# Recurrent stage of a two-layer gated network: a third buffer for the rows of M and of decay

**Trace summary.** How to read it: one execution, slowest core, us unless ns; L and a number is a source line. 1 busy time by engine, 2 the same in 40 slices (tenths; PEclk the granted TensorE clock), 3 DMA queues, 4 the chain that set the end, 5 groups by cost and what they waited for, 6 DMA issues and landing times. The chain is left out here.

```text
span 1876.9 us, 33554 instructions
## 1 busy us (share of the span) xinstructions
PE 1638.4 (87%) x10250; PEld 1297.7 (69%) x10251; DVE 1263.7 (67%) x2844; ACT 945.9 (50%) x2069; POOL 911.9 (49%) x1048
## 2 busy tenths in 40 slices
PE   5476639999969999999999999999999928999990
PEld 3376627777747777777777777777777717888870
DVE  5556846666657787887878878788887753344435
ACT  2244436666646666666666666666666622222210
POOL 2023344444336666676776766766767541222220
PEclk9787759999989999999999999999999968999995
DMA  6355124444452222222321222313222041222218
GB/s 234 87 136 107 51 93 155 166 148 160 148 169 79 74 85 74 79 85 86 93 88 55 96 82 91 105 54 96 85 82 74 22 159 62 69 71 67 73 56 271
DMA packets 115905, 190.83 MB, mean 102 GB/s; under 512 B 13313, under 2 KB 57473, under 8 KB 113473
## 3 DMA queue, kind: packets, MB, share of 16 engines
q1 hardware_dynamic: 104496, 167.29, 29.0%
q0 software_dynamic: 6480, 17.74, 2.5%
q10 hardware_dynamic: 4800, 4.20, 0.7%
HBM read 130.22 MB, written 58.89 MB: 101 GB/s over the span
## 5 line engine op out<-in xcount | busy, mean ns | idle before, releaser
L1871 POOL TENSOR_SCALAR xnT<-xnT,at_inverse_sums 128x512 f32<-128x512 f32 x512 | 346.9, 692 | 297.6 <-DVE at_inverse_sums L1738 296.7
L1522 PE MATMUL at_turned<-ident,xnT 128*128 128x128 f32 x2048 | 272.5, 274 | 2.6 <-POOL xnT L1871 1.9
L1522 PEld LDWEIGHTS at_turned<-ident,xnT 128*128 128x128 f32 x2048 | 236.4, 140 | 51.0 <-POOL xnT L1871 18.0
L1669 ACT ACTIVATE xnT<-at_scores_b,at_neg_max 128x512 f32<-128x512 f32 x256 | 176.7, 690 | 184.3 <-DVE at_neg_max L1744 182.7
L1744 DVE TENSOR_REDUCE at_neg_max<-at_scores_b 128x1 f32<-128x512 f32 x256 | 175.1, 684 | 21.0 <-PE at_scores_b L1514 19.1
L1669 ACT ACTIVATE xnT<-at_scores_a,at_neg_max 128x512 f32<-128x512 f32 x256 | 175.4, 685 | 0.1
L1744 DVE TENSOR_REDUCE at_neg_max<-at_scores_a 128x1 f32<-128x512 f32 x256 | 174.3, 681 | 0.2 <-PE at_scores_a L1514 0.2
L2387 POOL DMA_INDIRECT expert_result<-ex_y,ex_result_numbers x71 | 68.1, 959 | 215.7 <-DVE ex_result_numbers L2493 162.8
L1885 POOL TENSOR_TENSOR at_k_lo_twice<-at_k_raw,at_k_hi_twice 128x512 fp32r<-128x512 f32 x128 | 161.0, 1280 | 3.0 <-POOL rt_rows L2110 2.3
L2468 ACT ACTIVATE ex_hidden<-ex_h_psum 128x512 f32<-128x512 f32 x71 | 42.4, 597 | 206.0 <-PE ex_h_psum L2418 206.0
L1545 PE MATMUL at_out<-at_w,at_o_T 128*128 128x256 f32 x512 | 134.5, 385 | 8.6 <-DVE x_res L1759 7.9
(11 more groups left out here) (305 smaller groups left out, 3840.6 us busy)
## 6 DMA issues: line engine op xcount, KB each, us to landing
at_k_raw<-k_rows SPq DMA_DIRECT2D x256, 128.0 KB, 2.7
v_rows<-bn_v_out SPq DMA_DIRECT2D x32, 512.0 KB, 2.8
k_rows<-bn_k_out SPq DMA_DIRECT2D x32, 512.0 KB, 2.9
at_w_q<-wq_halves SPq DMA_DIRECT2D x64, 256.0 KB, 2.9
at_v<-v_rows SPq DMA_DIRECT2D x16, 1024.0 KB, 5.0
ex_rows<-expert_in SPq DMA_DIRECT2D x72, 128.5 KB, 2.0
gate_raw_weights<-M_rows SPq DMA_DIRECT2D x16, 512.0 KB, 6.3
x_res<-in_x SPq DMA_DIRECT2D x8, 512.0 KB, 5.2
```

Source lines behind the costliest of these rows:

```text
L1522: last = pe.transpose(tp[hd][:, j, :], pr[:, m, hd, j * P:(j + 1) * P], k.ident[:])
L1669: act.activation(pr[:, m, hd, :], bank[:], ACT.Exp, bias=nmax[:, m, hd:hd + 1], accum_out=sums[:, m, hd:hd + 1]).then_inc(exped, 1)
L1871: pool.tensor_scalar(pr[:, m, hd, :], pr[:, m, hd, :], rinv[:, m, hd:hd + 1], 1.0, ALU.mult, ALU.mult).then_inc(normed, 1)
```

**Starting point.**

| what | us |
|---|---|
| time, median of 3 runs | 1880.04 (1877.23 to 1882.49) |
| the profiled execution's own time | 1878.68 |
| its span | 1876.9 |
| busy: PE / DVE / ACT / POOL | 1638.4 / 1263.7 / 945.9 / 911.9 |
| recurrent stage: first M request, last use of a decay row by `q_decayed` | 80.3, 215.0 |
| `weigh` of unit 0, of unit 15 | 94.7, 225.2 |

**Computes.**

```
log_fg = log_sigmoid(fg);  cs = cumsum(log_fg)                 # gates: one value for each position and head
log_D  = (cs[:, None] - cs[None, :]  where causal, else -inf) + ig
m      = max(log_D, axis=-1);  D = exp(log_D - m)
C      = (q @ k.T / sqrt(64)) * D
h      = C @ v / (max(|sum(C)|, exp(-m)) + 1e-6)
out    = layernorm(h, per head) * scale                        # x = x + tanh(g) * out
```

**Change tried.** M and decay rows get a third buffer each, with a semaphore for each buffer. Unit 2's rows are requested ahead of the loop, and in the loop the request for unit n waits until unit n - 3 has been read. The requests for the k rows (`load_kn`) keep their places and their waits, ahead of the requests of the same n. Elsewhere some semaphores are merged to make room: one counts both the router's weights and the first expert weights (`gw_w1_in`), and `numbered` is folded into `made`.

```diff
-        mb = gi.space[:, 0, :].rearrange("p (u r s) -> p u r s", u=2, r=2)
+        NM = 3
+        mb = [gi.space[:, 0, 2 * S * u:2 * S * (u + 1)].rearrange("p (r s) -> p r s", r=2) for u in range(2)]
+        mb.append(sb("M_third", [P, 2, S])[:])
...
-        fb = sb("decay", [P, 2, S])
+        fb = sb("decay", [P, NM, S])
...
-        m_in, f_in = [sem("m_in0"), sem("m_in1")], [sem("f_in0"), sem("f_in1")]
+        m_in, f_in = [sem(f"m_in{u}") for u in range(NM)], [sem(f"f_in{u}") for u in range(NM)]
...
                     load_m(n)
                 for n in range(2):
                     load_f(n)
+                load_m(2)
+                load_f(2)
                 sp.wait_ge(kw_done, 1)
                 load_kn(sp, 2)
                 for n in range(2, NU):
...
                     if n % HP == 0 and b < B:
                         sp.wait_ge(kw_done, b - 1)
                         load_kn(sp, b)
-                    sp.wait_ge(d_exp, n - 1)
-                    load_m(n)
-                    sp.wait_ge(st_done, n - 1)
-                    load_f(n)
+                    if n >= NM:
+                        sp.wait_ge(d_exp, n - NM + 1)
+                        load_m(n)
+                        sp.wait_ge(st_done, n - NM + 1)
+                        load_f(n)
...
                 def q_decayed(n):
                     b, c, u = n // HP, n % HP, n % 2
-                    dve.wait_ge(f_in[u], 32 * (n // 2 + 1))
+                    w = n % NM
+                    dve.wait_ge(f_in[w], 32 * (n // NM + 1))
...
-                                             in1=fb[:, u, P:S], op0=ALU.mult, op1=ALU.mult)
+                                             in1=fb[:, w, P:S], op0=ALU.mult, op1=ALU.mult)
...
-                                pe.wait_ge(rt.gw_in, 16)
+                                pe.wait_ge(rt.gw_w1_in, 48)
...
-        self.pool.tensor_scalar(number, number, float(by), 1.0, ALU.add, ALU.mult).then_inc(self.rt.numbered, 1)
-        self.pool.wait_ge(self.rt.numbered, self.rt.numbers)
+        self.pool.tensor_scalar(number, number, float(by), 1.0, ALU.add, ALU.mult).then_inc(self.rt.made, 1)
+        self.pool.wait_ge(self.rt.made, MADE + 1 + self.rt.numbers)
```

More of the change, by code:

```diff
@@ L352, in load_m @@
                 def load_m(n):
-                    b, c, u = n // HP, n % HP, n % 2
+                    b, c, u = n // HP, n % HP, n % NM
                     src = m_d[HP * c:HP * c + 2, b:b + 1, :].rearrange("r a s -> a r s").broadcast_to([P, 2, S])
-                    sp.dma_start(mb[:, u, :, :], src).then_inc(m_in[u], 16)
+                    sp.dma_start(mb[u], src).then_inc(m_in[u], 16)
                 def load_f(n):
-                    b, c, u = n // HP, n % HP, n % 2
+                    b, c, u = n // HP, n % HP, n % NM
                     for r in range(2):
@@ L452, in mask @@
                 def mask(n):
-                    u = n % 2
-                    pool.wait_ge(m_in[u], 16 * (n // 2 + 1))
+                    u = n % NM
+                    pool.wait_ge(m_in[u], 16 * (n // NM + 1))
                     stand_alone(pool, k)
-                    at = mb[:, u, :, :].rearrange("p r (j s) -> p (r j) s", j=NT)
+                    at = mb[u].rearrange("p r (j s) -> p (r j) s", j=NT)
                     pool.affine_select(out=at, in_=at, compare_op=ALU.is_ge, fill=huge, base=0,
@@ L483, in decay @@
                         for j in range(NT):
-                            last = act.activation(dt[:, u, r, j * P:(j + 1) * P], mb[:, u, r, j * P:(j + 1) * P], ACT.Exp,
+                            last = act.activation(dt[:, u, r, j * P:(j + 1) * P], mb[n % NM][:, r, j * P:(j + 1) * P], ACT.Exp,
                                                   bias=acol[:, j, HP * c + r, b:b + 1], scale=-1.0)
@@ L549, in states @@
                     dve.wait_ge(ds_done, n + 1)
+                    w = n % NM
                     if n < 2:
-                        dve.wait_ge(f_in[u], 32)
+                        dve.wait_ge(f_in[w], 32)
                     step(dve.tensor_copy(st[:, u, 0, :], dsp[:, 0:2 * VW]))
@@ L554, in states @@
                         new = dve.scalar_tensor_tensor(out=st[:, u, j, :], in0=st[:, u, j - 1, :],
-                                                       scalar=fb[:, u, P * (j + 1) - 1:P * (j + 1)],
+                                                       scalar=fb[:, w, P * (j + 1) - 1:P * (j + 1)],
                                                        in1=dsp[:, 2 * VW * j:2 * VW * (j + 1)],
@@ L1452, in before @@
                 def before():
-                    sp.dma_start(rt.gw[:], d["gate_w"].rearrange("(c p) e -> p c e", p=P)).then_inc(rt.gw_in, 16)
+                    sp.dma_start(rt.gw[:], d["gate_w"].rearrange("(c p) e -> p c e", p=P)).then_inc(rt.gw_w1_in, 16)
                     load_wq(0)
@@ L1478, in body @@
                             sp.dma_start(rt.w1_lo[:, b, :, :].bitcast(F32),
-                                         d["w1"][b].rearrange("(c p) n -> p c n", p=P)).then_inc(rt.w1_in, 16)
+                                         d["w1"][b].rearrange("(c p) n -> p c n", p=P)).then_inc(rt.gw_w1_in, 16)
                         if p == GP_ and not last:
@@ L1483, in body @@
                             load_v(b + 1, 0)
-                batches(sp, before, body, lambda: sp.wait_ge(rt.w1_in, 16 * NE))
+                batches(sp, before, body, lambda: sp.wait_ge(rt.gw_w1_in, 16 * (NE + 1)))
             @block.tensor
@@ L1952, in __init__ @@
         self.w1_lo = sb("w1_lo", [P, NE, DC, FE], F32R)
-        self.w1_in = sem("w1_in")
         self.xT = sb("rows_T", [P, DC, S])
@@ L1977, in __init__ @@
         self.turned, self.copied, self.logits, self.ranked = sem("turned"), sem("copied"), sem("logits"), sem("ranked")
-        self.rows_ready, self.numbered, self.made, self.gw_in = sem("rows_ready"), sem("numbered"), sem("made"), sem("gw_in")
+        self.rows_ready, self.made, self.gw_w1_in = sem("rows_ready"), sem("made"), sem("gw_w1_in")
         self.first_out, self.second_out = sem("first_out"), sem("second_out")
@@ L2245, in copy_rows_T @@
                         act.activation(rt.xT[:, c, :], tp[c][:], ACT.Copy).then_inc(rt.copied, 1)
-                act.wait_ge(rt.w1_in, 16 * NE)
+                act.wait_ge(rt.gw_w1_in, 16 * (NE + 1))
                 for e in range(NE):
```

**After the run.** Change in run time: -0.2%.

The changed kernel takes 1876.51 us (median of 12 runs, 1872.12 to 1879.43), the kernel before beside it 1880.22 us. The ratio is 0.998, 95% interval 0.997 to 0.9989: a gain of 3.7 us, between about 2 and 6. The forecast was 1877.5.

A forecast was written before the change was run, and what follows sets the result against it. VectorE sets the recurrent stage's pace, waiting for decay rows held up mid-stage by the k request in SyncE's order. Only the start gains: 1.93 us plus some 0.6 of 4.20, so 1880.0 - 2.5 = 1877.5 us, range 1873.0 to 1882.0.

The forecast's parts named there:

- a third buffer changes nothing for units 4, 6, 8 and 10: Middle of the recurrent stage: the k request ahead in SyncE's order, not buffers, holds M and decay back; no gain.
- only the start gains: Start of the recurrent stage: waits for decay rows of units 2 and 3 shrink, at most 6.1 us, estimate 2.5 us.
- The sum: Gain at units 2 and 3: the 1.93 us wait whole and some 0.6 of the 4.20 us, 2.5 us.
- the return: Unit 2, stage start: part of the 4.20 us decay wait returns as a TensorE wait, some 0.6 us won.
- The way to a slower kernel: Stage start: unit 2's early 768 KB share the DMA engines, up to 5.8 us later, 1885.8 us; slower 0.06.
- the later units inherit the gain: Recurrent stage after the start: every later unit keeps the estimated 2.5 us gained at units 2 and 3.

**Why the prediction was right, with one term too small.**

The main cause. The stage works on 16 units, and for each one SyncE requests two broadcast tensors, M and decay. In most of the stage they came late not for want of a buffer but because SyncE issues its requests in program order, and the request for the k rows, ahead of them, waits for VectorE to finish weighing an older batch of k. SyncE spent 56.4 us of the stage in that wait before the change and 52.5 us after it. With a third buffer for the k rows, so that the request waits for the weighing one batch further back, that wait fell to 4.0 us and the changed kernel from 1876.5 to 1856.1 us, with the k request in the same place and the same bytes. With the k request put behind M and decay it took 1854.4 us, and with that move but only two buffers of M and decay 1857.5 us. The change itself, in the middle of the stage, loosened waits that were over already, and gained 3.7 us (ratio 0.998, 0.997 to 0.9989) by unit 2's rows, which the third buffer lets it request ahead of the loop.

Step by step:

- The prediction said that a third buffer changes nothing for units 4, 6, 8 and 10, since the k request and not a buffer holds their rows up. That held. VectorE's waits for these units' decay rows sum to 25.8 us against 24.6 before, the k request ahead of unit 8's rows left 0.03 us after the weighing of k had ended, unit 8's M was requested 21.7 us after its buffer was free, and the eight units from 3 to 11 took 78.1 us against 77.8 before. With the looser waits in the loop but without the early request the ratio was 0.9993 (0.9984 to 1.0002). That kernel has the merged semaphores too, which the prediction counted at nothing.
- It said that only the start gains. That held. The early request of unit 2 without the looser waits gave 0.9978 (0.9969 to 0.9987), the same as the whole change.
- The sum was too small: 2.5 us predicted, 3.7 measured. The times alone do not part the two (the interval is about 2 to 6 us); the trace does. VectorE had waited 4.20 us for the decay rows of unit 2 and 1.93 us for those of unit 3. The sum counted the second whole and only 0.6 of the first, since most of the first was to come back as a wait for TensorE. The trace after shows that return: the copy of unit 2's state products waits 2.53 us, where it had waited for nothing (2.54 with the early request alone). So 1.7 of the 4.20 us were won, not 0.6, and of the 1.93 us 1.6. The term that was mis-sized is the return: 3.6 assumed, 2.53 measured.
- The way to a slower kernel, that unit 2's early 768 KB delay the first units, did not come about: VectorE's first wait for decay rows was 8.87 us, before 10.06, and the multiplication by D of unit 0 starts 14.1 us behind the first M request, before 14.4.
- It said that the later units inherit the gain. They do: 3.8 us ahead at unit 3, 3.5 at unit 11.

The DMA page of the Trainium skill (DMA: Bandwidth & Descriptors, section Rules for kernel authors) advises to issue a DMA early, compute, and wait for it late, so that its fixed setup cost overlaps with the work. The runs agree, as the early request of unit 2's rows won 3.7 us. They also show what bounds an early issue in this kernel: a request left no earlier than the slowest wait ahead of it in SyncE's program let it. A third buffer for M and decay behind the k request gave 0.2%; the k request moved behind them gave 1.3% even with two buffers. The Trainium skill's page Trainium Kernel Development and Optimization, section Best Practices, asks for two buffers to overlap transfers with work. Here two were nearly enough once the order was mended, and the third was worth 3.1 us.

**What to carry to other kernels.**

Before adding a buffer, compare the time at which the late request leaves with the time at which its own buffer was free; if the request leaves just behind something else, look for the wait that stands ahead of it in the same engine's program. What the issuing engine itself waits for says it outright: here 56.4 us for the weighing of k. Order the requests of one engine by when their waits end and when their data is needed: a request whose data is needed four units later, as k's was, does not belong ahead of one that is needed in the next. A wait that shows under one tensor's name (decay) can belong to another (k).

**What the runs showed of the hardware.**

TensorE's granted clock fell for some microseconds in this stage, and not at the same step in every trace. Timeline of the kernel before and of the changed kernel, the same scores, of unit 13:

```profile
200.64 2.08 PE L389 MATMUL ml_qk<-xnT,ctxT 64*128 64x128 f32 x16
```

```profile
196.09 1.16 PE L394 MATMUL ml_qk<-xnT,ctxT 64*128 64x128 f32 x16
```

The first ran with a granted clock of 0.53 (200 to 208 us, near the lower of the two levels, 1.2 GHz), the second at 1.00 (196 to 202 us, 2.4 GHz). The changed kernel's trace has such a stretch too, but earlier: 0.57 from 188 to 196 us, and a short one later (0.50, 206 to 208 us). Just before the two long stretches TensorE had stood idle, 2.05 us for VectorE in the kernel before and 2.48 us for ScalarE in the changed one; before the clock rose again it had been busy without a gap (198 to 206 us and 190 to 194 us).

The place of the stretches goes with a difference at the stage's end: from the multiplication by D of unit 11 to that of unit 15 the changed kernel's trace takes 27.6 us, the one before 29.4, and all of it lies between units 12 and 13 (10.2 us against 12.0). The span of that trace is 6.6 us shorter, where the medians differ by 3.7. With the early request alone the scores of unit 15 fell into the lower level instead (0.50, 212 to 219 us), again 2.08 us, and units 11 to 15 took 29.1.

Over all seven kernels, the three whose loop waits for M and decay as tightly as the kernel before take 29.1 to 29.5 us for these units, and the four with looser waits 27.1 to 28.2, although VectorE waits for no decay rows there, before or after the change. That may be a small effect of the looser waits on the place of these stretches, or chance: each kernel has one trace, and for this change the medians show no such effect (0.998 for the whole change, 0.9978 for the early request alone). It stays open. With single traces of a stage like this, a difference of one or two us is no finding, and the medians decide.
